# A new order of steps at the ends of the attention halves, in their third round, in expert 0 and at the entry of the layers, with idle products

## The diff under test

Five places are touched. At the end of a half, the last weigh of the half and the copy of its result (`collect`) move behind the first row of the next half, and the turn back and the merge behind its second row. In the third round (k is 2) `input_parts` moves one round later, behind the exps of the fourth round. In expert 0 of the first mixture the second image's router product goes ahead of expert 0's first products, the exp of the router's softmax goes ahead of the first silu with the table of Exp loaded for it, and DVE's softmax and the first pick go ahead of expert 0's products on DVE. At the layers' entry idle products are added (7, 6, 10, then one per row of the first half), the residual moves behind the projections, and the table of Exp is loaded there. In the last half the casts of the next mixture's first weights on ACT (`first_high`) move from rounds 5 to 8 to row 12, and idle products are added there and at the start of the last mixture; three idle products ahead of the layers are dropped.

```diff
             idle_products(2, 2)
+            route(1).then_inc(router_done, 1)
             first_products(0)
-            route(1).then_inc(router_done, 1)
             first_products(1)
...
-            nc.scalar.activation(table_carrier[:, :], eps5[0:1, 0:1], ACT.Silu)
+            nc.scalar.activation(table_carrier[:, :], eps5[0:1, 0:1], ACT.Exp)
             weights_high(act, 1, False)
...
             mixture_base(1)
+            act.wait_ge(exp8_in, 1)
+            nc.scalar.activation(m_work[:, :, :], m_work[:, :, :], ACT.Exp).then_inc(exp8_done, 1)
+            nc.scalar.activation(table_carrier[:, :], eps5[0:1, 0:1], ACT.Silu)
             for e in range(E1):
                 gate(e, 0)
                 if e == 0:
                     gate(e, 1)
-                    act.wait_ge(exp8_in, 1)
-                    nc.scalar.activation(m_work[:, :, :], m_work[:, :, :], ACT.Exp).then_inc(exp8_done, 1)
...
-            weights_low(dve, 0, True)
             dve.wait_ge(router_done, 1)
             softmax8_begin(dve, step, logits, shape)
-            weights_low(dve, 1, False, 0)
...
-            low(0, 1)
+            weights_low(dve, 0, True)
             softmax8_end(dve, step, 1, shape)
...
             best(m_p, m_pick)
             step(nc.vector.scalar_tensor_tensor(m_rest[:, :, :], m_pick[:, :, :], -2.0, m_p[:, :, :], ALU.mult, ALU.add))
+            weights_low(dve, 1, False, 0)
+            weights_low(dve, 1, False, 1)
+            mid(0, 0)
+            weights_low(dve, 1, False, 2)
+            weights_low(dve, 1, False, 3)
+            low(0, 0)
+            mid(0, 1)
             best(m_rest, m_rest)
+            low(0, 1)
+            mid(0, 2)
+            mid(0, 3)
+            low(0, 2)
+            low(0, 3)
...
-        MERGE_AT, APPLY_AT, UP_AT, FIRST_SHIFT, DOWN_AT = 0, 3, 6, 12, 13
+        MERGE_AT, APPLY_AT, UP_AT, FIRST_SHIFT, DOWN_AT = 1, 3, 6, 12, 13
...
         def mlp(s, b, n, closing=False):
 
+            s.weigh(b, n, STEPS - 1)
+            s.collect(b, n, QUADS - 1)
             s.turn_back(b, n, QUADS - 1)
...
             s.turn(b, n, 1)
+            s.fill(4)
             for m in range(MLPC):
                 s.up(b, n, m)
+            s.fill(2)
...
             for u in range(ROWS):
+                if u == 0 and mlp_of is not None:
+                    s.row_free(o, mlp_of)
                 s.row(b, n, u)
                 if u == FIRST_SHIFT:
                     s.shift(b, n, 0)
+                    if closing:
+                        for k in range(4):
+                            s.first_high(k)
+                if mlp_of is None:
+                    s.fill(1)
                 if mlp_of is not None:
+                    if u == 0:
+                        s.weigh(o, mlp_of, STEPS - 1)
+                        s.collect(o, mlp_of, QUADS - 1)
                     if u == MERGE_AT:
                         s.turn_back(o, mlp_of, QUADS - 1)
-                    if u == MERGE_AT + 1:
                         s.merge(o, mlp_of, QUADS - 1)
...
-                    if k == QUERY_AT - 1:
-                        s.input_parts(o, project_of)
...
+                    if k == QUERY_AT:
+                        s.input_parts(o, project_of)
...
-                s.weigh(b, n, k)
+                if k < STEPS - 1:
+                    s.weigh(b, n, k)
...
-                if k % NT == NT - 1:
+                if k % NT == NT - 1 and k < STEPS - 1:
                     s.collect(b, n, k // NT)
 
         def begin(s):
             s.entry_norm()
             s.weight_parts(0)
+            s.fill(7)
             s.turn(0, 0, 0)
+            s.fill(6)
             s.input_parts(0, 0)
-            s.entry_residual(0)
...
+            s.exp_table()
+            s.fill(10)
+            s.entry_residual(0)
             s.entry_residual(1)
...
+                def fill(self, n):
+                    idle_products(4, n)
...
+                def row_free(self, b, n):
+                    pe.wait_ge(probs_ready[b], n * UNITS + UNITS - 1)
...
-                    for k in range(WARM if closing else 4):
+                    for k in range(WARM + 2 if closing else 4):
...
+                def exp_table(self):
+                    nc.scalar.activation(table_carrier[:, :], eps5[0:1, 0:1], ACT.Exp)
...
-                def first_weights(self, k):
+                def first_high(self, k):
...
             turn_last(pe, 1, (5, 7))
+            idle_products(6, 3)
...
             last.then_inc(router_done, 1)
+            idle_products(6, 2)
```

More of the change, by code:

```diff
@@ L1403, in side_free, with row_free @@
             def side_free(self, b, n): pass
+            def row_free(self, b, n): pass
             def up(self, b, n, m): pass
@@ L1410, in first_weights, with first_high, fill, exp_table @@
             def first_weights(self, k): pass
+            def first_high(self, k): pass
             def load_project(self, n): pass
             def load_mlp(self, n): pass
+            def fill(self, n): pass
+            def exp_table(self): pass
         def mlp(s, b, n, closing=False):
+            s.weigh(b, n, STEPS - 1)
+            s.collect(b, n, QUADS - 1)
             s.turn_back(b, n, QUADS - 1)
@@ L1752, in layers_tensor @@
             s = Tensor()
-            idle_products(0, 3)
             pe.wait_ge(presets, PRESETS)
```

## The program it belongs to

```python
# mixture 1: 8 experts of width 384, the best 2 of each token
probs = softmax(xf @ router_w.T)
_, top_idx = top_k(probs, 2)
comb_w = probs * one_hot(top_idx, 8).sum(axis=1)
h = silu(xf @ gate_w[e].T) * (xf @ up_w[e].T)
y += (h * comb_w[:, e]) @ down_w[e].T

# eight layers, 12 heads of 16
for l in range(8):
    xn = layernorm(out, ln1_g[l], ln1_b[l])          # then q, k, v per head
    attn = softmax(q @ k.T / sqrt(16)); out = out + attn @ v
    h = gelu(layernorm(out, ln2_g[l], ln2_b[l]) @ w1[l].T + b1[l])
    out = out + (h @ w2[l].T + b2[l])

# mixture 2: 8 experts of width 768, the 1024 largest gates of all
gate = top_k(softmax(xf @ gate_weight.T).T.reshape(-1), 2 * S)
out = gelu(xf @ w1[e] + b1[e]) @ w2[e] + b2[e];  y += gate[e] * out
```

## The kernel as it stood

| | before |
|---|---|
| time, median of 3 runs | 1117.1 us (1104.56 to 1120.3) |
| the profiled execution's own time | 1106.28 us |
| its span in the profile | 1104.5 us |
| mean granted TensorE clock | 0.979 of full |
| PE busy | 1006.1 us (91%) |
| DVE busy | 701.6 us (64%) |
| ACT busy | 564.8 us (51%) |
| chain that ended last: PE, DVE, ACT | 76%, 10%, 6% |

### Profiler output for the unedited kernel

How to read it: one execution, slowest core, us unless ns; L and a number is a source line. 1 busy time by engine, 2 the same in 40 slices (tenths; PEclk the granted TensorE clock), 3 DMA queues, 4 the chain that set the end, 5 groups by cost and what they waited for, 6 DMA issues and landing times.

```text
span 1104.5 us, 19529 instructions
## 1 busy us (share of the span) xinstructions
PE 1006.1 (91%) x7021; PEld 782.9 (71%) x7021; DVE 701.6 (64%) x1688; ACT 564.8 (51%) x1015; POOL 82.2 (7%) x144
## 2 busy tenths in 40 slices
PE   6999998997899998998998998998998997999998
PEld 3778678996566665665765765765775674899997
DVE  0866567776666666666666566566566565486875
ACT  0452455652355555555546546546546535675562
POOL 1011010000000100000001001001001001000000
PEclk9999999998599999999999999999999999899999
DMA  9300012222021031031031031031031120332200
GB/s 346 98 1 1 24 46 80 86 70 72 4 57 50 1 102 49 1 102 48 1 102 48 6 96 48 14 89 48 22 80 48 28 67 1 117 96 84 72 1 18
DMA packets 36079, 64.19 MB, mean 58 GB/s; under 512 B 7128, under 2 KB 22016, under 8 KB 35264
## 3 DMA queue, kind: packets, MB, share of 16 engines
q1 hardware_dynamic: 36032, 63.55, 20.1%
HBM read 41.19 MB, written 0.44 MB: 38 GB/s over the span
## 4 chain that ended last, share of the span: by engine, by line
PE 76%; DVE 10%; ACT 6%; issue 5%; DMA 1%; ACTq 0%; POOL 0%; SPq 0%; DVEq 0%
PE bank L714 11%; PE bank L968 11%; PE bank L1744 9%; PE bank L1690 8%; PE bank L1704 7%; PE bank L1663 5%; PE bank L1035 4%; PE bank L2269 3%; ACT probs L1802 3%; PE bank L1627 2%; PE bank L1640 2%; DVE minus_max L1931 2%; PE bank L1711 2%; PE bank L2270 2%; PE bank L328 1%
## 5 line engine op out<-in xcount | busy, mean ns | idle before, releaser
L1931 DVE TENSOR_REDUCE minus_max<-bank 96x2 fp32r<-96x576 f32 x288 | 211.8, 749 | 72.6 <-PE bank L1663 70.3
L1802 ACT ACTIVATE probs<-bank 96x576 f32<-96x576 f32 x288 | 170.5, 642 | 49.3 <-PE bank L1690 44.3
L1663 PE MATMUL bank<-qk_stack 127*96 127x288 f32 x576 | 163.3, 370 | 11.9 <-DVE minus_max L1931 7.1
L1690 PE MATMUL bank<-qk_stack 128*96 128x288 f32 x576 | 125.2, 325 | 25.1 <-ACT probs L1802 23.3
L1690 PEld LDWEIGHTS bank<-qk_stack 128*96 128x96 f32 x576 | 74.5, 164 | 89.6 <-ACT probs L1802 81.4
L1663 PEld LDWEIGHTS bank<-qk_stack 127*96 127x96 f32 x576 | 86.4, 169 | 49.1 <-DVE minus_max L1931 26.5
L714 PE MATMUL bank<-xT,w 128*128 128x288 f32 x384 | 111.0, 414 | 6.8 <-ACT xT L1769 6.8
L1744 PE MATMUL bank<-w,hidT 128*96 128x192 f32 x576 | 110.1, 328 | 0.7 <-ACT hidT L1809 0.7
L1704 PE MATMUL bank<-probs,v_ext 128*32 128x288 f32 x1152 | 100.7, 422 | 7.3 <-ACT probs L1802 7.3
L1744 PEld LDWEIGHTS bank<-w,hidT 128*96 128x96 f32 x576 | 89.2, 163 | 3.9 <-issue 2.8
L1809 ACT ACTIVATE hidT<-bank,m_cols 128x288 f32<-128x288 f32 x96 | 48.2, 502 | 80.9 <-PE bank L714 80.9
(11 more groups left out here) (344 smaller groups left out, 1880.5 us busy)
## 6 DMA issues: line engine op xcount, KB each, us to landing
qk_stack<-qk_parts SPq DMA_DIRECT2D x96, 216.0 KB, 3.5
w<-in_w SPq DMA_DIRECT2D x12, 576.0 KB, 4.8
w<-in_w_a SPq DMA_DIRECT2D x12, 384.0 KB, 4.5
patches<-in_patches SPq DMA_DIRECT2D x4, 1024.0 KB, 10.2
gate_up_w<-in_gate_up_a SPq DMA_DIRECT2D x8, 384.0 KB, 3.2
gate_up_w<-in_gate_up_b SPq DMA_DIRECT2D x16, 192.0 KB, 3.7
w<-in_w_b SPq DMA_DIRECT2D x16, 192.0 KB, 4.7
down_w<-in_down SPq DMA_DIRECT2D x8, 288.0 KB, 2.8
```

The lines of the kernel that those rows point to most:

```text
L1663: last = nc.tensor.matmul(bank[0:TILE, 2 * (u % 2) + r, 0:TOK], qk_stack[0:SHIFT_ROW, b, 2 * g + r, 0, j * TILE:(j + 1) * TILE], qk_stack[ ...
L1690: last = nc.tensor.matmul(bank[0:TILE, 2 * (u % 2) + r, 0:TOK], qk_stack[:, b, 2 * g + r, 1, t * TILE:(t + 1) * TILE], qk_stack[:, b, 2 * ...
L1802: nc.scalar.activation(probs[0:TILE, u % 4, :, :], bank[0:TILE, 2 * (u % 2):2 * (u % 2) + 2, 0:TOK], ACT.Exp, scale=float(DH) ** -0.5).the ...
L1931: nc.vector.tensor_reduce(minus_max[:, j, 2 * g:2 * g + 2], bank[0:TILE, 2 * (u % 2):2 * (u % 2) + 2, 0:TOK], AX.X, ALU.max, negate=True). ...
```

## Forecast, written ahead of the run

PE was taken as the engine to keep fed in the layers. Terms of 10, 4.5, 5.5, 3 and 3 us summed to 26 us, taken as 25: from 1117.1 to 1092 us, range 1075 to 1106 us.

## On the chip

New time over old: 0.9608, so faster.

| | before | after |
|---|---|---|
| time, median | 1112.02 us (1104.56 to 1120.3, 4 runs) | 1077.03 us (1060.3 to 1096.13, 4 runs) |
| ratio, with 95% interval | | 0.9608 [0.9509, 0.9708] |
| the profiled execution: time, span | 1106.28, 1104.5 us | 1074.25, 1072.3 us |
| mean granted clock of that execution | 0.979 | 0.985 |
| PE, DVE, ACT busy | 91%, 64%, 51% | 95%, 65%, 52% |

The kernel is faster by 3.9%. The ratio compares executions of like state; that of the medians, which are 35 us apart, is 0.9685. The executions of the changed kernel lie further apart than those of before, and they go with the granted clock: the fastest, 1060.3 us, had a clock of 0.999 and a span of 1058.3 us, the slowest, 1096.13 us, one of 0.965.

The account below looks back on a forecast made before the run.

Parts of the forecast that it names:

- The half's end: End of each half: first row maximum ahead of the copy starts DVE about 0.3 us earlier, 4.5 us in 15 halves.
- The third round: Third round of each half: casts behind the exps spare PE's 0.93 us wait; net 0.65 us in 15 halves, 10 us.
- The layers' entry: Entry to the layers: keeping the clock up from 0.50, with the Exp table loaded early, gives an estimated 3 us.
- Expert 0: First mixture, around the router's picks, PE idle 6.0 of 12 us: moving exp, softmax and first pick ahead gives 5.5 us.
- The last half: Last half, where busy ACT holds PE at 4.11 of 6 us: casting weights earlier and idle products give 3 us.
- The way to the other side: Layers: late casts and deferred weigh delay queries, merge and MLP, 0.8 us a half; net 12 us lost, 1125 us.

## Looking back

### Why the prediction fell short

The forecast was 25 us, 1117.1 to 1092 us with 1075 us as the lower end. The measured ratio of 0.9608 makes 1117.1 us into 1073.3 us, 44 us less (the medians, 1112.02 and 1077.03 us, are 35 us apart). The direction and the places were right; the sizes were too small. **The main cause of the gain is the order of the layers' halves**: 3.52 us in each layer's period of two halves, 24.5 us in the seven periods of the trace. Moving the casts of the third round alone took a layer from 82.03 to 80.38 us, and the new order at the halves' ends alone took it to 80.13 us; together they make 78.51 us.

- **The half's end is the step that failed.** I put the first row maximum 0.3 us earlier in each half, 4.5 us in all. It begins 1.08 us earlier relative to the last exp (0.13 us after it instead of 1.21 us), and a half is 0.95 us shorter with this order alone, which in 15 halves is 14 us. What I had left out is in the diff: the first row waits for 23 of the 24 exps, because it writes banks that the last exp does not read. PE multiplies it under that exp, at 507.21 us while the exp ends at 507.61. With the row made to wait for all 24, a layer took 79.56 us, so 0.52 us of the 0.95 us is this overlap; the 0.43 us without it is near what I had counted.
- **The third round** was right in its mechanism and a little small. I took 0.93 us of PE's wait, less 0.3 us that the queries would wait for the late casts: 0.65 us a half, 10 us. Alone it gave 0.83 us a half, 12 us in 15 halves: the queries' weight load waits 0.24 us, but PE is turning the result of the first quad of heads meanwhile, and its own list of waits has none for these parts in the layers' rounds.
- **The layers' entry** was mis-sized: I gave it 3 us as an estimate, because row maxima set the pace. From the last expert's down products to the first up product it became 8.42 us shorter. At the clock of 0.50 the maxima alone did not set the pace: a row's products (0.81 us) and its maximum (0.77 us) took turns, while in the changed kernel 14 maxima follow one another in 9.60 us. From the first maximum to the first scores this is 2.8 us (16.45 to 13.63 us); 5.3 us lie behind, from there to the up product (28.95 to 23.64 us), most of it rounds of the first half, of which my reason said nothing. Taking the idle products away put the clock back to 0.50 in part of the stretch and cost 3.93 us; the two new orders gave 1.02 and 0.99 us here, each alone; the load of the Exp table, 1.28 us, left the chain; the other 1.2 us were not told apart.
- **Expert 0** was counted at 5.5 us. Alone, its stretch is 6.78 us shorter and PE is busy 11.27 of 12 us in place of 6.02. Its trace's span is 4.2 us shorter, and the kernel's time shows nothing of this alone (ratio 0.9979 [0.9946, 1.0013]). In the changed kernel, with a fall of the clock near 137 us in both profiles, the stretch up to the last down products is 4.49 us shorter than with the old order.
- **The last half** was counted at 3 us and gave 5.27 us by the two traces. From the first scores behind the transposes for the last mixture to the end of the last weigh it took 7.47 us instead of 9.74 (the casts of the weights no longer stand between the exps), from there to the MLP 7.27 us at a clock of 1.00 instead of 8.75 us at 0.78, and the MLP 13.60 us at 1.00 instead of 15.11 us at 0.90. No run took the casts, the idle products and the new order at the half's end apart here.

Summed by the traces, with expert 0 from the run in which it stood alone and the clock did not fall near 137 us, the parts make 6.8 + 8.4 + 24.5 + 5.3 + 0.5 = 45.5 us against my 26 us. From the span of 1104.5 us that leads to 1059 us, and the fastest execution, at a clock of 0.999, had a span of 1058.3 us. The profiled execution had 1072.3 us because TensorE ran at 0.50 from about 137 to 167 us, which cost 13.29 us: the kernel with expert 0's new order alone did the same steps at 1.00 in that much less. The comparison with the fastest execution is one of numbers, as no trace of it was kept.

The way to the other side that I named, late queries and a late merge that cost 0.8 us a half, did not come: a half is 1.76 us shorter.

### What to carry to other kernels

Where two stages follow each other on the same engines, look at what the first instruction of the next stage really needs. If it is only a buffer that comes free one step before the last, put it ahead of the last step's tail: here that was worth 0.95 us at each of some 15 ends, more than half of it from running under the last exp. When such a gain is sized, follow the wait to the very count of the semaphore, and take the pace from the first instruction of the bound engine relative to the last exp rather than from idle time. An instruction that waits for something late should not stand ahead of one whose inputs are there, on an engine that works in order.

### What was not expected of the hardware

TensorE's clock fell to 0.50 near 137 us in the profiles of all four kernels that hold the changed layers (the changed kernel, the one without idle products at the entry, the one with the row behind the last exp, and the one with the old expert 0), and in none of the four that lack part of them (before, the one with the third round's order alone, the one with the halves' ends alone, the one with expert 0's order alone). Up to there all of them do the same products on PE, and PE was busy 6.00 of 6.00 us from 130 to 136 us and from 136 to 142 us in the changed kernel. So idle time just before it is not what it follows here, and it seems not to come in every execution: the changed kernel's fastest one had a mean clock of 0.999. Its cause was not found, and no run decides whether it comes with the changed layers or by chance: the executions of the kernel before also had mean clocks from 0.966 to 0.986, and only one execution of each kernel left a trace. It makes 13.29 us between the two traces that have the same steps there, and 14.0 us in 1072 by the spans (the profile less the fastest execution), as much as one of the two moves in the layers.
